# Dense layers of seven batch tiles placed after the last cross step, and a bias folded into prologue weights

**Profiler page.** The page is one execution under the profiler, slowest core; times in us unless marked ns, Lnnn a source line. Parts: engine busy times, 40 slices in busy tenths (PEclk is TensorE's granted clock), DMA queues, the critical chain, the costliest instruction groups (busy, mean ns, idle before and its releaser), DMA issues.

```text
span 1976.6 us, 34846 instructions
## 1 busy us (share of the span) xinstructions
PE 1733.9 (88%) x10330; PEld 1455.2 (74%) x10330; DVE 1635.1 (83%) x6277; ACT 925.0 (47%) x2490; POOL 1261.4 (64%) x1112
## 2 busy tenths in 40 slices
PE   0487898999999999999999999999999999998511
PEld 0264565666666799999999999999999998665311
DVE  5578698787887349994699779959998999998897
ACT  3446557655665355555555555555555652000000
POOL 6755576665672288998799889988988992000000
PEclk9788899999999999999999999999999999999855
DMA  6676776665564258992489759958977888999996
GB/s 184 170 225 197 223 218 198 192 201 154 174 179 127 74 188 268 300 313 82 128 295 307 240 164 307 308 192 272 307 261 242 276 274 301 401 384 370 407 395 254
DMA packets 156089, 481.89 MB, mean 244 GB/s; under 512 B 22276, under 2 KB 34529, under 8 KB 155772
## 3 DMA queue, kind: packets, MB, share of 16 engines
q1 hardware_dynamic: 124394, 412.07, 60.8%
q0 software_dynamic: 19200, 61.47, 11.0%
q10 hardware_dynamic: 12306, 6.12, 1.1%
HBM read 478.04 MB, written 1.54 MB: 243 GB/s over the span
## 4 chain that ended last, share of the span: by engine, by line
PE 68%; DVE 13%; issue 8%; DMA 4%; ACT 4%; POOL 2%; SPq 0%; ACTq 0%; DVEq 0%
PE ps L1306 22%; PE ps L1317 17%; PE ps L1310 11%; PE ps L1282 8%; DVE le L810 5%; DVE full L789 3%; DMA w<-in_w 3%; PE ps L1148 3%; DVE junkv L683 3%; PE ps L1176 2%; PE ps L1244 2%; POOL x L643 1%; PE ps L1264 1%; ACT pm L926 1%; DVE w7L L798 1%
## 5 line engine op out<-in xcount | busy, mean ns | idle before, releaser
L653 POOL TENSOR_TENSOR crossL<-full,crossH 128x512 fp32r<-128x512 f32 (+1 forms) x528 | 640.7, 1229 | 172.0 <-ACT crossH L1050 166.4
L789 DVE SCALAR_TENSOR_TENSOR full<-ps,gate,wins 128x512 f32<-128x512 f32 (+3 forms) x924 | 495.5, 557 | 209.3 <-PE ps L1282 207.4
L810 DVE SCALAR_TENSOR_TENSOR le<-le,ps 128x300 f32<-128x300 f32 x1600 | 651.7, 457 | 3.7 <-DMA le<-in_le 3.6
L1317 PE MATMUL ps<-w,full 128*128 128x300 f32 x1896 | 560.2, 430 | 19.7 <-DMA w<-in_w 19.5
L1306 PE MATMUL ps<-w7H,crossH 128*128 128x300 f32 x1892 | 538.1, 302 | 0.5 <-DVE w7L L798 0.5
L1306 PE MATMUL ps<-w7L,crossH 128*128 128x300 f32 x1892 | 533.8, 300 | 0.0
L1050 ACT ACTIVATE crossH<-full 128x512 fp32r<-128x512 f32 (+1 forms) x528 | 310.4, 588 | 417.4 <-DVE full L789 335.4
L643 POOL DMA_INDIRECT x<-in_table,idx x400 | 392.8, 982 | 121.3 <-issue 115.8
L1317 PEld LDWEIGHTS ps<-w,full 128*128 128x128 f32 x1896 | 347.7, 194 | 127.1 <-DMA w<-in_w 30.4
L1306 PEld LDWEIGHTS ps<-w7L,crossH 128*128 128x128 f32 x1892 | 356.6, 189 | 12.9
L1306 PEld LDWEIGHTS ps<-w7H,crossH 128*128 128x128 f32 x1892 | 356.1, 188 | 6.8 <-DVE w7L L798 2.7
(11 more groups left out here) (100 smaller groups left out, 984.5 us busy)
## 6 DMA issues: line engine op xcount, KB each, us to landing
le<-in_le SPq DMA_DIRECT2D x320, 750.0 KB, 4.8
w<-in_w SPq DMA_DIRECT2D x521, 300.0 KB
x<-in_table,idx POOLq DMA_INDIRECT x400, 3.4
wins<-rows_out ACTq DMA_DIRECT2D x7, 640.0 KB, 4.5
stage<-in_pick SPq DMA_DIRECT2D x1, 1502.0 KB, 6.1
w<-in_w SPq DMA_DIRECT2D x2, 703.1 KB
rows_out<-qT ACTq DMA_DIRECT2D x7, 150.0 KB
h<-in_vi SPq DMA_DIRECT2D x1, 710.0 KB, 4.8
```

Of the source, the lines that this page charges most:

```text
L653: nc.gpsimd.tensor_tensor(crossL[:, p % NH, 0:n], full[:, ring(p, 0, len(active(p)))], crossH[:, p % NH, 0:n].bitcast(f32), ALU.subtract). ...
L789: last = nc.vector.scalar_tensor_tensor(full[:, ring(p, n, w)].rearrange("p (t b) -> p t b", b=P), ps[:, ABANK + BUNCH_OF[p] % 2, shared(p ...
L810: last = nc.vector.scalar_tensor_tensor(le[:, c % ZR, k % ZK, :], le[:, c % ZR, k % ZK, :], 1.0, ps[:, OUT_BANK[t], 0:EMB], ALU.mult, ALU. ...
L1317: last = nc.tensor.matmul(ps[:, ACC + SLOT[t], 0:EMB], full[:, ring(s, n, 1)], w7[:, m % WS, k, :], start=False, stop=(s == END[t] - 1))
```

**Old kernel.**

| | before |
| --- | --- |
| time, median of 3 runs (lowest, highest) | 1980.37 us (1980.13, 1980.5) |
| profiled execution: its own time, its span | 1978.49 us, 1976.6 us |
| mean granted TensorE clock | 0.955 |
| TensorE (PE) busy | 1733.9 us, 88% |
| VectorE (DVE) busy | 1635.1 us, 83% |
| ScalarE (ACT) busy | 925.0 us, 47% |
| GpSimd (POOL) busy | 1261.4 us, 64% |
| DMA, mean over the span | 244 GB/s |

**Computes.**

```python
q1 = attn_pool(x, w1, b1, w2); q2 = attn_pool(x, w3, b3, w4)   # softmax over the 50 rows
h  = concat([q1, q2]) @ w5 + b5                                # 1024 x 300
f6 = h @ w6 + b6
iu, ju = triu_indices(300, k=1)
cross = h[:, iu] * h[:, ju] * (v @ v.T)[iu, ju]                # 1024 x 44850
f7 = cross @ w7 + b7                                           # the cross part
out8 = concat([f6, f7]) @ w8 + b8
z = einsum('bu,bku->bk', out8, label_embedding)                # 200 key scores a sample
t = relu(concat([z, dense_ctx]) @ W_top1 + b_top1)             # 216 -> 512
t = relu(t @ W_top2 + b_top2)                                  # 512 -> 256
y = t @ W_top3                                                 # 256 -> 1
```

**Change tried.** The `top` units of a tile are placed at step 1,044 (`NSTEP + 4`) at the earliest, behind the last tile's `fin` and `finish_out8`. The bias `b7` is no longer added in the cross stream: its product with the second half of `w8` is added to the bias row of the folded weights by three products in the prologue, and a tile's first cross product starts its sum. With that a load of the bias row, a tile of ones and its memset go.

```diff
@@ plan()
                 zend[t] = s
-                b = s + 1
+                b = max(s, NSTEP + 3) + 1
                 for u in range(TOP):
                     b = place(("top", t, u), b) + 1
@@ buffers, loads
-        ones = sb("ones", [1, P])
-        bias = sb("bias", [1, EMB])
-        w6T = sb("w6T", [CH + 1, 3, EMB + 1], at=ends["w7"])
+        w6T = sb("w6T", [CH + 1, 3, EMB + 1 + CH + 1], at=ends["w7"])
-                             (ident[:, :], t_ident), (bias[:, :], t_bias)):
+                             (ident[:, :], t_ident)):
-            nc.gpsimd.memset(ones[:, :], 1.0).then_inc(init_done, 1)
@@ fold_weights()
-                                                w8[0:k, c, :], start=(c == 0), stop=(c == 2))
+                                                w8[0:k, c, :], start=(c == 0), stop=(a > 0 and c == 2))
+                    if a == 0:
+                        for c in range(3):
+                            nc.tensor.matmul(ps[0:CH + 1, FOLD, 0:EMB], w6T[0:CH, c, EMB + 1:EMB + CH + 2],
+                                             w8[0:CH, 3 + c, :], start=False, stop=(c == 2))
@@ add(s)
-                    if JOIN[t] == s:
-                        if BEFORE[t] is not None:
-                            pe.wait_ge(f7_out, BEFORE[t] + 1)
-                        nc.tensor.matmul(ps[:, ACC + SLOT[t], 0:EMB], ones[:, :], bias[:, :],
-                                         start=True, stop=False)
+                    if JOIN[t] == s and BEFORE[t] is not None:
+                        pe.wait_ge(f7_out, BEFORE[t] + 1)
...
-                                             start=False, stop=False)
+                                             start=(s == JOIN[t] and w is wh), stop=False)
...
-                                                w7[:, m % WS, k, :], start=False, stop=(s == END[t] - 1))
+                                                w7[:, m % WS, k, :], start=(s == JOIN[t]), stop=(s == END[t] - 1))
@@ on the host
+    folding[0:CH, :, EMB + 1 + CH] = a["L0_rec_b7"].reshape(3, CH).T
```

More of the change, by code:

```diff
@@ L382, in block_of, with build @@
     return max(t - 1, 0) // PARTS
-def build(nc, t_table, t_ids, t_offs, t_le, t_w7, t_vi, t_vj, t_att, t_w5, t_w6, t_w8, t_bias,
+def build(nc, t_table, t_ids, t_offs, t_le, t_w7, t_vi, t_vj, t_att, t_w5, t_w6, t_w8,
           t_wt1, t_bt1, t_wt2, t_bt2, t_wt3, t_dense, t_ident, t_sel, t_mask, t_pick, out):
@@ L629, in _ @@
             nc.gpsimd.memset(neg_at[:, :, :], LEAST).then_inc(init_done, 1)
-            pool.wait_ge(att_in, 8 * 16)
+            pool.wait_ge(att_in, 7 * 16)
             for n in range(2 * BT):
@@ L817, in _ @@
             dve.wait_ge(wv_ready, 1)
-            dve.wait_ge(init_done, 7)
+            dve.wait_ge(init_done, 6)
             scores(0, range(ROWS_FIRST))
@@ L942, in tail_unit @@
                     if j == 0:
-                        act.wait_ge(init_done, 7)
+                        act.wait_ge(init_done, 6)
                         if t > 1:
@@ L1129, in _ @@
         def _(pe):
-            pe.wait_ge(att_in, 8 * 16)
+            pe.wait_ge(att_in, 7 * 16)
             for head in range(2):
@@ L1317, in add @@
                         last = nc.tensor.matmul(ps[:, ACC + SLOT[t], 0:EMB], full[:, ring(s, n, 1)],
-                                                w7[:, m % WS, k, :], start=False, stop=(s == END[t] - 1))
+                                                w7[:, m % WS, k, :], start=(s == JOIN[t]), stop=(s == END[t] - 1))
                 last.then_inc(summed, 1)
             pe.wait_ge(wv_ready, 1)
-            pe.wait_ge(init_done, 7)
+            pe.wait_ge(init_done, 6)
             pool_rows(0, range(ROUNDS))
@@ L1389, in chunks @@
         return np.concatenate([m, more], axis=0)
-    folding = np.zeros((CH + 1, 3, EMB + 1), np.float32)
+    folding = np.zeros((CH + 1, 3, EMB + 1 + CH + 1), np.float32)
     m = np.concatenate([a["L0_rec_w6"][0:CH], a["L0_rec_b6"][None], a["L0_rec_w6"][CH:]], axis=0)
-    folding[0:CH] = m.T.reshape(3, CH, EMB + 1).transpose(1, 0, 2)
+    folding[0:CH, :, 0:EMB + 1] = m.T.reshape(3, CH, EMB + 1).transpose(1, 0, 2)
+    folding[0:CH, :, EMB + 1 + CH] = a["L0_rec_b7"].reshape(3, CH).T
     folding[CH, 0, CH] = 1
@@ L1404 @@
         "w8": chunks("w8", "b8"),
-        "bias": a["L0_rec_b7"][None],
         "wt1": a["W_top1"].reshape(2, 108, HID1).transpose(1, 0, 2),
```

**Forecast.** TensorE was taken as the bound until about 1,690 us, then the DMA, with VectorE full or close to it. From 1980 us, a 30 us ceiling of savings less 10 us for VectorE gave 1960 us, range 1950 to 1973 us.

**Effect.** New time over old: 0.9839, so faster.

The kernel after took 1947.66 us (median of 4 runs, 1945.67 to 1951.67) against 1980.25 us before (median of 4 runs, the three above and one more): a ratio of 0.9839, 95% interval 0.9827 to 0.9852, so 32.6 us less. The profiled execution of after took 1951.67 us, the longest of the four, with a span of 1949.8 us; the spans of the two traces therefore differ by 26.8 us only.

The account below looks back on a forecast made before the run.

Parts of the forecast that it names:

- TensorE's time for a dense pass, about 5 us a tile for tiles 0 to 4: Dense layers of tiles 0 to 4, in the TensorE-bound stage: moving them out of TensorE's stream saves 25 us.
- Ten microseconds taken off because VectorE was full: Where VectorE has no idle time left it becomes the bound before TensorE's saving is used up: about 10 us lost.
- The bias products, 4 us counted of their 6.7: Eight bias products in the cross stream held 6.7 us in 16 records; perhaps 4 us show, as records overlap.
- Tile 5's layers in the stage full of DMA, nothing to 5 us: Tile 5's dense layers lie in the DMA-bound stage after about 1,690 us: moving them gives nothing to 5 us.
- The three products added to the prologue, 1 to 2 us at most: Three more products in the prologue cost 1 to 2 us at most, beside other waits there.
- The way to a slower kernel, label loads held back by the moved layers: Last 100 us: low-clock dense layers delay label loads while VectorE eats the earlier saving: about 1987 us; slower given 0.03.

**Why the prediction was wrong.**

The forecast was 1960 us with 1950 as the lower end; the kernel took 1947.66 us. The direction and the source of the gain were right. The size was not, 32.6 us where 20 were forecast, because 10 us were taken off for VectorE.

**The main cause.** The dense layers of tiles 0 to 5 stood in the one stream that TensorE issues in order, ahead of the feature products that VectorE needs for its next cross rows; they now run after the last cross product, beside the key scores of the last two tiles, where TensorE was mostly idle before. With the dense layers alone moved the kernel took 1955.17 us against 1980.06 us: 24.9 of the 32.6 us; in its trace VectorE waited 30.6 us less for features. The change of the bias alone took 1974.92 us, 5.1 us less. The two add to 30.0 us; the other 2.6 us lie within the intervals of these runs.

**TensorE's time for a dense pass, about 5 us a tile for tiles 0 to 4: right.** When the starts of TensorE's cross products are subtracted between the two traces, the lead of the kernel after grows by 5.0, 4.5, 4.6, 5.6 and 5.7 us at the five places, 25.4 us, of which some 2 us are given back soon behind tile 4. It is the time of the products and not of the waits between them: with the four units of a tile spread out and still in the stream the kernel took 1978.28 us against 1980.06 us, an interval of 0.9982 to 1.0001.

**Ten microseconds taken off because VectorE was full: the step that failed.** The prediction read VectorE at 60.00 of 60 us and concluded that it would become the bound before TensorE's saving was used up. That row came from a stretch without a dense layer in it. These are the stretches of the kernel before that hold the layers of tiles 0 to 4 (us; busy time of TensorE, its weight loads, VectorE, ScalarE and GpSimd; granted clock, DMA share, GB/s):

```profile
880.00:900.00 20.00, 19.64 (x143) 18.68 (x142) 10.05 (x24) 10.54 (x23) 15.10 (x12) 1.00 0.58 193
...
1120.00:1130.00 10.00, 10.00 (x77) 9.41 (x76) 2.94 (x4) 4.52 (x12) 6.51 (x6) 1.00 0.22 84
1300.00:1312.00 12.00, 12.00 (x91) 11.37 (x91) 4.50 (x10) 6.47 (x15) 8.02 (x7) 1.00 0.47 168
1484.00:1497.00 13.00, 12.28 (x92) 11.60 (x91) 7.27 (x25) 7.10 (x18) 7.72 (x8) 1.00 0.58 191
1664.00:1676.00 12.00, 11.42 (x69) 9.00 (x69) 8.46 (x39) 2.81 (x9) 0.00 (x0) 1.00 0.81 275
```

TensorE is busy nearly throughout, and VectorE for 2.94 of 10 up to 8.46 of 12 us. The layers of tiles 0 to 2 stand where one tile's key scores have ended and the next tile's have not begun (tile 0's end at 884.5 us, tile 1's begin at 973.0 us), so VectorE has room there in any case: from 900 to 960 us, without a dense layer, it is busy for 27.97 of 60 us beside TensorE's 60.00. At tile 3's two layers, with key scores going on, VectorE stands idle for 2.12 and 3.05 us, because TensorE's next features stand behind the layer. The saving and VectorE's idle time were for the most part the same microseconds. As far as the lead shows, some 2 us behind tile 4's layers and about 1 us at the last two joins were given back in stretches with VectorE full, 3 us where 10 were taken off. Without the deduction the same sum would have been 1950 us.

That VectorE is nearly full beside the key scores was read rightly: with 23 us of further VectorE work spread over the scores of tiles 0 to 4, the kernel after took 1961.94 us, 14.3 us more. The Trainium skill, "Perfetto Trace Analysis", section "Identifying the Most-Contended Engine", takes occupancy on VectorE as a fair measure of how near it is to its limit. In the stretches with key scores the runs agree in the main, as 14.3 of the 23 us were paid.

Even there TensorE's layers are not free. With the layers of tiles 0 to 4 put into the midst of the next tile's scores the kernel took 1977.98 us against 1978.89 us, and VectorE stood idle for 2.15 and 1.82 us behind tile 3's two layers. Only tile 4's layers, which then stood at 1,707 us, in the stage in which TensorE has room (57.53 of 60 us), cost VectorE no pause. TensorE writes the features into two PSUM banks in turn, VectorE reads them from there, and with three or four tiles active a bank holds one step's features; that this is why VectorE cannot work ahead is argued from the kernel and was not tried with more banks.

The Trainium skill, "Perfetto Trace Analysis", section "Optimization Strategy", has one look for the gaps between the instructions of the engine in question and for what blocks it there. The gap of 3.05 us ahead of the cross row at 1492.15 us, released by a TensorE feature product, was in the trace of before.

**The bias products, 4 us counted of their 6.7: within what was measured.** The change of the bias alone measured 5.1 us, and the interval of its ratio (0.997 to 0.9989) holds 2.2 to 5.9 us. Each product that went moved the later ones by 0.79 us at tiles 1 to 7, 5.5 us in all; of this 0.4 to 0.5 us at the last but one join and 0.7 us at the last, both in stretches with key scores, were given back shortly after.

**Tile 5's layers in the stage full of DMA, nothing to 5 us: right.** They gave 2.7 us.

**The three products added to the prologue, 1 to 2 us at most: right.** They ended about 20 us before TensorE's wait for VectorE did, and that wait ended at 85.26 us after and 85.47 us before. The profiled execution after lost 3.5 us behind that, but TensorE's clock was the main reason: its products of `w5` took 6.37 us at a granted clock of 0.51, where they took 3.30 us at 1.00 both before and in the kernel with the bias change alone, whose prologue is the same as after's.

**The way to a slower kernel, label loads held back by the moved layers: did not come.** VectorE's idle time for label loads was 3.7 us before and after. The moved layers ran at less than the full clock at times (3.79 us for one) and had to wait for ScalarE and for the output store, but TensorE still stood idle for 30.98 us ahead of the last tile's layers.

**What to carry to other kernels.**

Read the idle time at the place of the work that is to be moved, not the busy share of a stretch without it: here VectorE was busy for 60 of 60 us in the one and for 29 to 71% of the time at the others. A saving may be cut by another engine's limit only if that engine is busy in the very microseconds that are saved. Where two engines hand each other work through two buffers and both are full, as here beside the key scores, extra work on either of them cost time: 14.3 of 23 us on VectorE, 4.4 to 6.5 us a tile on TensorE. Work that nothing waits for can go behind the last use of the shared stream, into the time in which that engine waits for the end.

**What was not expected of the hardware.**

The bias product has one row in its contraction, and yet it cost more than a full one here. At its first appearance within the running stream of before, TensorE shows:

```profile
251.75 0.77 PE L1292 MATMUL ps<-bias,ones 1*128 1x300 f32 x2
252.45 1.02 PE L1317 MATMUL ps<-w,full 128*128 128x300 f32 x3
```

One product of one row took 0.77 us in two records, where the chain of before has four records of the 128-row products in 1.01 us, 0.5 us for each product. At each of the seven joins in the running stream the change moved the later products by 0.79 us. Why the product is longer than a full product is open; it was not tried.

The TensorE clock in the prologue differed between executions of the same instructions: the kernel after and the one with the bias change alone have the same prologue, and were granted 0.75 and 1.00 in the 6 us from 92 us on, behind waits for VectorE of 17.14 and 16.80 us. That is 3 us on the products of `w5` alone, 6.37 against 3.30 us. What made one execution come up later than the other is open too.
